# Two transformer layers on 8 cores: output and second feed-forward products by token tile, stack transfers from three queues, and a new table of the planner

## The chip, the cores and the metric

The kernel runs on the 8 cores of one Trainium2 chip. Each core works on 2 of the 16 sequences by itself; the cores exchange nothing. The metric is the device time of one execution in microseconds (us), that of the slowest core. Two times that differ by less than 2% are called the same.

## The reference

The reference applies two layers to x (16 sequences, 256 tokens, 256 features) with a context of the same shape. Each attention has 16 heads of 16 features; the feed-forward width is 1024. Cut to what matters:

```python
# layer 0: x attends to the context; q, k, v by one 16x16 matrix for every head
attn = softmax(where(mask == 0, -1e20, q @ k.T) / sqrt(256)) @ v
x = layernorm(attn @ w_out + b_out + x) * g1 + beta1
x = layernorm(relu(x @ w_ff1 + b_ff1) @ w_ff2 + b_ff2 + x) * g2 + beta2
# layer 1: norms first; self attention with a mask of 256 x 256, then attention to the context
h = layernorm(x) * ln1_g + ln1_b;  x = x + mha(h, h, h, mask)
h = layernorm(x) * ln2_g + ln2_b;  x = x + mha(h, ctx, ctx)
h = layernorm(x) * ln3_g + ln3_b;  x = x + relu(h @ ff_w1 + b1) @ ff_w2 + b2
```

## The kernel before

**Stages.** A core has two sequences, which the code calls lanes (s = 0, 1). There are three attentions, l = 0 (layer 0), l = 1 (self attention) and l = 2 (context attention of layer 1), and two feed-forwards, 0 behind attention 0 and 1 at the end. Tokens are cut into TT = 2 tiles of 128.

**One attention.** Products that need more precision than one pass gives are made of a high and a low part. q and k (L1104) come out of PE transposed; ACT writes the high part (L890) and DVE the low one (L985). Both are then copied by DMA into q_stack and k_stack, 128 rows in which several heads and the parts lie interleaved: two transfers for q's high part and one for its low part, four and two for k (`fill_stack`, L683 and L689). A score product contracts over such a stack. It is made twice: once to get each row's maximum ("max", PE L1143 with the mask's bias from L1134 at l=1, DVE L1005), and once transposed for the exponential ("exp", PE L1148, ACT L924). In between DVE joins and negates the maxima, PE transposes them, ACT copies them (nmT, L898), and a DMA puts them into a row of q_stack (L721). pv (PE L1295) multiplies the probabilities with v and a column of ones. DVE divides ("oc": transpose L1031, reciprocal L1036, normal_t L1038, transpose L1045).

**Behind an attention.** o (PE L1255) is the output product, 8 matmuls over both token tiles into one PSUM bank; DVE adds the residual (y, L1051, 128x512), then "ls" makes statistics of both tiles (L1059, L1066). "lr" is POOL's: it adds epsilon (vare, L812) and takes the power −1/2 (L815). "ln" (DVE L1092) makes hx, "th" (PE L1213) transposes it, ACT applies the gain (turned, L904), and DVE makes the two parts of hT (L990, L992). ff1 (PE L1104, ACT L912) and ff2 (PE L1274, 32 matmuls, and again L1051) follow. Behind feed-forward 0 there are two norms, one after the other ("lz" L1075 and L1089 belong to the first).

**Other work.** POOL issues the loads of weights and inputs (L793), splits the weights into parts (L777, L779) and makes residual terms (rx L804 and L807, rs L826 and L834). A load may wait for a gate, named in `AFTER`.

**Order.** No engine's order is written by hand. A planner (`merge`) places every step on the engines that it uses, by a table of costs (`COSTS`), and chooses by the longest tail plus a table of numbers (`BONUS`); `HELD` and `LANDS` add that a buffer is held or an input has landed. What it places on an engine is that engine's program (`BY`). Where the plan leaves PE idle, `WARMERS` puts dummy bf16 products into a free PSUM bank (L1155). PSUM has 2 banks for the dense products, 4 for scores, 2 for pv; a product waits until the bank's last user has been read.

The stack transfers before, where SP has all parts of q and k but two sets that ACT has:

```python
elif kind in ("stq", "stk"):
    fill_stack(sp, step, (1,) if step[:2] in (("stk", 0), ("stq", 1)) else (0, 1))
```

## Time and profile before

| | us |
|---|---|
| median of 3 runs | 255.04 |
| the runs | 251.97, 255.04, 255.96 |
| the profiled execution | 254.99 |
| its span on the slowest core, first to last instruction | 251.7 |
| spans of the eight cores | 244.6 to 251.7 |
| PE busy in the span | 223.7 |
| DVE, ACT, POOL busy in the span | 150.7, 90.1, 77.5 |

The profile is one execution, recorded on the slowest core. The span leaves out the 3.3 us of the execution that lie before its first and after its last instruction. Busy time counts instructions of an engine, warm-up products among PE's. A wait is the time in which an engine had its next instruction at hand and something else was not done. "PEclk" or the clock of a stretch is the share of TensorE's full speed that was granted. Times in the timeline count from the start of the span.

### The profile page before, as it was taken

How to read it: one execution, taken by the hardware profiler on the slowest of the kernel's cores; microseconds unless marked ns; L12 is line 12 of the kernel's file. 1: busy time of each engine (PE TensorE's matmuls, PEld its weight loads, DVE VectorE, ACT ScalarE, POOL GpSimd, SP SyncE). 2: the span in 40 equal slices, each digit the busy share in tenths (PEclk: the TensorE clock that was granted, in tenths of full speed). 3: DMA queues.
4: the chain of work that ended last, by engine and by line, in shares of the span. 5: the costliest groups of instructions: out<-in, count | busy, mean ns of one | idle time of the engine just before them, and what ended most of it. 6: DMA issues, size and time to landing. Idle time of an engine off the chain costs nothing. (4 is left out here: it accounts for less than half of the span.)

```text
span 251.7 us, 3874 instructions; the slowest of 8 cores (244.6 to 251.7 us)
## 1 busy us (share of the span) xinstructions
PE 223.7 (89%) x1444; PEld 155.7 (62%) x1444; DVE 150.7 (60%) x304; ACT 90.1 (36%) x182; POOL 77.5 (31%) x130
## 2 busy tenths in 40 slices
PE   5889479979899969679979999997999999899994
PEld 2334245647588959355646757765745666588973
DVE  7449366985732742846987485467998946551101
ACT  5231403766340330111116434741233495431320
POOL 8032429462967386596000002003000003030000
PEclk9799958999999999959999999999999999999999
DMA  5686774370001402813900000405230000000101
GB/s 136 197 256 164 186 264 169 88 222 1 10 0 13 175 3 86 270 60 88 304 30 4 5 5 16 115 8 188 65 128 5 3 4 3 0 0 3 42 0 42
DMA packets 11666, 21.11 MB, mean 84 GB/s; under 512 B 1564, under 2 KB 6636, under 8 KB 11392
## 3 DMA queue, kind: packets, MB, share of 16 engines
q1 hardware_dynamic: 7504, 9.38, 12.2%
q0 software_dynamic: 2096, 9.11, 11.9%
q10 hardware_dynamic: 2048, 2.38, 3.3%
q8 instruction: 11, 0.18, 0.3%
q14 instruction: 7, 0.06, 0.1%
HBM read 10.45 MB, written 0.52 MB: 44 GB/s over the span
## 5 line engine op out<-in xcount | busy, mean ns | idle before, releaser
L1005 DVE TENSOR_REDUCE m_tok<-score_ps 128x2 f32<-128x512 f32 x96 | 59.2, 685 | 18.1 <-PE score_ps L1143 18.0
L924 ACT ACTIVATE probs<-score_ps 128x512 f32<-128x512 f32 x96 | 50.3, 605 | 49.9 <-PE score_ps L1148 49.4
L1143 PE MATMUL score_ps<-k_stack,q_stack 128*128 128x512 f32 x96 | 44.6, 528 | 8.0 <-DMA q_stack<-qT 7.6
L1155 PE MATMUL dense_ps<-warm_in 128*128 128x512 bf16 x121 | 40.4, 434 | 2.2 <-DVE warm_in L930 1.0
L1148 PE MATMUL score_ps<-q_stack,k_stack 128*128 128x256 f32 x192 | 41.1, 334 | 0.4
L812 POOL TENSOR_SCALAR vare<-mv 128x2 f32<-128x2 f32 x10 | 2.2, 219 | 113.7 <-DVE mv L1066 113.7
L1148 PEld LDWEIGHTS score_ps<-q_stack,k_stack 128*128 128x128 f32 x192 | 30.4, 191 | 8.4 <-ACT probs L924 2.6
L1051 DVE TENSOR_TENSOR y<-dense_ps,res 128x512 f32<-128x512 f32 x10 | 6.9, 692 | 40.4 <-PE dense_ps L1274 28.3
L1143 PEld LDWEIGHTS score_ps<-k_stack,q_stack 128*128 128x128 f32 x96 | 18.9, 203 | 16.3 <-issue 8.7
L1274 PE MATMUL dense_ps<-ff_w,hid 128*128 128x256 f32 x128 | 28.4, 380 | 0.4 <-ACT hid L912 0.4
L1274 PEld LDWEIGHTS dense_ps<-ff_w,hid 128*128 128x128 f32 x128 | 24.2, 190 | 4.2 <-issue 0.8
L912 ACT ACTIVATE hid<-dense_ps,col 128x256 f32<-128x256 f32 x32 | 13.4, 470 | 34.8 <-PE dense_ps L1104 34.8
L1104 PE MATMUL dense_ps<-hT,ff_w 128*128 128x256 f32 x192 | 25.3, 287 | 0.3 <-DVE hT L992 0.3
L1295 PE MATMUL pv_ps<-probs,v_ones 128*32 128x256 f32 x384 | 25.4, 390 | 0.0
L1104 PEld LDWEIGHTS dense_ps<-hT,ff_w 128*128 128x128 f32 x192 | 23.8, 188 | 1.6 <-DVE hT L992 0.5
L1155 PEld LDWEIGHTS dense_ps<-warm_in 128*128 128x128 bf16 x121 | 11.8, 107 | 19.5 <-issue 10.2
L1295 PEld LDWEIGHTS pv_ps<-probs,v_ones 128*32 128x32 f32 x384 | 10.5, 111 | 9.4 <-issue 3.2
L1255 PE MATMUL dense_ps<-o_w,attn 128*128 128x256 f32 x48 | 11.7, 387 | 2.9 <-DVE attn L1045 2.9
L1134 PE MATMUL score_ps<-bias_qk,ident_bf 128*128 128x512 bf16 x32 | 12.4, 387 | 1.7 <-DMA q_stack<-qT 1.5
L1092 DVE TENSOR_SCALAR hx<-y,mv,rstd 128x256 f32<-128x256 f32 x16 | 10.4, 689 | 5.0 <-POOL rstd L815 5.0
L904 ACT ACTIVATE turned<-dense_ps,gain 128x256 f32<-128x256 f32 x16 | 8.2, 566 | 13.6 <-PE dense_ps L1213 13.6
L1134 PE MATMUL score_ps<-bias_kq,ident_bf 128*128 128x512 bf16 x32 | 12.4, 389 | 0.0
(93 smaller groups left out, 254.1 us busy)
## 6 DMA issues: line engine op xcount, KB each, us to landing
q_stack<-qT SPq DMA_DIRECT2D x14, 256.0 KB, 2.5
k_stack<-kT SPq DMA_DIRECT2D x24, 128.0 KB, 2.4
ff_w<-in_ff POOLq DMA_DIRECT2D x4, 512.0 KB, 7.2
ff_w<-in_ff POOLq DMA_DIRECT2D x2, 1024.0 KB, 7.1
ff_w<-in_qkv POOLq DMA_DIRECT2D x2, 768.0 KB, 6.5
k_stack<-ctxT ACTq DMA_DIRECT2D x8, 128.0 KB, 3.8
row<-in_rows POOLq DMA_DIRECT2D x2, 512.0 KB, 7.0
q_stack<-qT ACTq DMA_DIRECT2D x4, 256.0 KB, 3.3
```

The costliest lines, as they stand in the source:

```text
L912: last = nc.scalar.activation(hid[:, m], d[:, f], ACT.Relu, bias=col[:, c:c + 1])
L924: nc.scalar.activation(probs[:, use % 2, 2 * kt + k::4], score_ps[:, BANK[step]], ACT.Exp, scale=HD ** -0.5).then_inc(probs_ready.sem, 1)
L1005: nc.vector.tensor_reduce(m_tok[:, s, hs, t, j::HSLOTS], score_ps[:, BANK[step]], AX.X, ALU.max).then_inc(max_taken.sem, 1)
L1092: last = nc.vector.tensor_scalar(hx[:, s, t], y[:, s, t], mv[:, s, t, 0:1], rstd[:, s, t:t + 1], ALU.subtract, ALU.mult)
L1104: mm = nc.tensor.matmul(ps, w(a, k), mov(b, k), start=(n == 0 and k == 0), stop=(n == 2 and k == FT - 1))
L1134: nc.tensor.matmul(bank_, ident_bf[:], bias.to_broadcast([P, 2, S]), start=True, stop=False)
L1143: return nc.tensor.matmul(bank_, q_stack[:, s, slot, P * t:P * t + P], k_stack[:, s, slot], start=(l != 1), stop=True)
L1148: mm = nc.tensor.matmul(bank_[:, h], k_stack[:, s, slot, h, P * kt:P * kt + P], q_stack[:, s, slot], start=(l != 1), stop=(l != 1 or h == 1))
L1155: nc.tensor.matmul(into.rearrange("p a (b q) -> p (a b) q", q=P), warm_in[:, 0], warm_in[:].to_broadcast([P, 4, P]), start=True, stop=True)
L1255: mm = nc.tensor.matmul(d[:, t], attn[:, s, f, P * t:P * t + P], o_w[:, l, f], start=(f == 0), stop=(f == FT - 1))
L1274: mm = nc.tensor.matmul(d[:, t], hid[:, k, P * t:P * t + P], ff2_w[:, l, k], start=(k == 0), stop=(k == NF - 1))
L1295: mm = nc.tensor.matmul(pv_ps[32 * j:32 * j + 32, turn % PV_BANKS, g % 2], v_ones[:, s, kt, SLOTS * h + 2 * g + k, :], probs[:, PROBS[l, s ...
```

## The change

The output product, ff2, the residual addition and the norm's steps become one step for each token tile, each with a PSUM bank of its own; the epsilon addition moves from POOL to DVE. The steps q, k, ct (context), th, m1 (mask) and nm are cut in two, so that the high and the low part, or an addition and its DMA, have places of their own in the order. The stack transfers are cut by part: k's high part on SP (skh, 4 transfers), its low part on POOL (skl, 2), q's high part on ACT (sqh, 2), its low part on SP (sql, 1). The five loads that waited for lane 0's first maxima wait for lane 1's low q part. POOL sets the mask rows of k_stack at l=0, and behind l=0 q_stack's mask rows are cleared in place of k_stack's. The tables are new; the warm-ups go from 121 to 96, some of them into score banks.

```diff
-HELD = [(("ff1",), ("ff2",)), (("q",), ("stq",)), (("k",), ("stk",))]
+HELD = [(("ff1",), ("ff2",), TT), (("q",), ("sqh", "sql"), 2), (("k",), ("skh", "skl"), 2)]
...
-         "rows0": ("nm", 0, 0, 0), "x0": ("nm", 0, 0, 0), "x1": ("nm", 0, 0, 0),
-         "ff1_00": ("nm", 0, 0, 0), "ff1_01": ("nm", 0, 0, 0), "ff2_0": ("nm", 0, 0, 1), "rows1": ("pv", 0, 0, 1),
+         "rows0": ("sql", 0, 1), "x0": ("sql", 0, 1), "x1": ("sql", 0, 1),
+         "ff1_00": ("sql", 0, 1), "ff1_01": ("sql", 0, 1), "ff2_0": ("sn", 0, 0, 1), "rows1": ("pv", 0, 0, 1),
...
+BONUS = {('cl', 0, 0): -51, ('cl', 0, 1): -246, ('ct', 0, 0): 122, ('ct', 0, 1): -1, ('ctx0', 0): -28,
...
-                    elif kind in ("stq", "stk"):
-                        fill_stack(sp, step, (1,) if step[:2] in (("stk", 0), ("stq", 1)) else (0, 1))
+                    elif kind in ("sql", "skh"):
+                        fill_stack(sp, step)
...
+                    elif kind == "skl":
+                        fill_stack(pool, step)
...
-                    elif kind in ("stq", "stk"):
-                        fill_stack(act, step, (0,))
+                    elif kind == "sqh":
+                        fill_stack(act, step)
...
-                        pool.wait_ge(stats.sem, stats.after(("ls", l, s)))
-                        nc.gpsimd.tensor_scalar(vare[:, s], mv[:, s, :, 1], EPS, None, ALU.add
-                                                ).then_inc(eps_added.sem, 1)
-                        pool.wait_ge(eps_added.sem, eps_added.after(step))
+                        pool.wait_ge(stats.sem, stats.after(("ls", l, s, TT - 1)))
                         nc.gpsimd.tensor_tensor(rstd[:, s], vare[:, s], minus_half[:], ALU.pow
...
-                        nc.vector.tensor_tensor(y[:, s], d, res[:, s], ALU.add).then_inc(ev.sem, 2)
+                        t = step[3]
+                        nc.vector.tensor_tensor(y[:, s, t], d[:, 0], res[:, s, t], ALU.add).then_inc(ev.sem, 2)
...
+                        nc.vector.bn_stats(st[:, s, t], y[:, s, t]).then_inc(stats_part.sem, 1)
                         dve.wait_ge(stats_part.sem, stats_part.after(step))
...
+                        last = nc.vector.bn_aggr(mv[:, s, t], st[:, s, t])
+                        if t == TT - 1:
+                            last.then_inc(averaged.sem, 1)
...
+                            nc.vector.tensor_scalar(vare[:, s], mv[:, s, :, 1], EPS, None, ALU.add).then_inc(stats.sem, 1)
...
-                                               lambda: m == 0 and ready(("th", 3 * l, s)))
+                                               lambda: m == 0 and lower_part((3 * l, s)))
...
-                        for t in range(TT):
-                            for k in range(NF):
-                                mm = nc.tensor.matmul(d[:, t], hid[:, k, P * t:P * t + P], ff2_w[:, l, k],
-                                                      start=(k == 0), stop=(k == NF - 1))
+                        t = step[3]
+                        for k in range(NF):
+                            mm = nc.tensor.matmul(d[:, 0], hid[:, k, P * t:P * t + P], ff2_w[:, l, k],
+                                                  start=(k == 0), stop=(k == NF - 1))
```

The order on two engines, each before and after.

On SP, from the setting of k_stack's row of ones on (rows, ctxT, qT and nmT are the sources of the transfers, `x3` their number), before:

```order
L709 DMA k_stack<-rows 2x8x256 x2
L742 DMA k_stack<-rows 1x8x256 x2
L689 DMA k_stack<-ctxT 16x8x256 x2
L683 DMA q_stack<-qT 32x4x512 x3
L709 DMA k_stack<-rows 2x8x256 x2
L742 DMA k_stack<-rows 1x8x256 x2
L689 DMA k_stack<-ctxT 16x8x256 x2
L721 DMA q_stack<-nmT 4x4x256
L683 DMA q_stack<-qT 32x4x512 x3
```

and after:

```order
L751 DMA k_stack<-rows 2x8x256 x2
L743 DMA k_stack<-ctxT 16x8x256 x4
L737 DMA q_stack<-qT 32x4x512
L743 DMA k_stack<-ctxT 16x8x256 x4
L774 DMA q_stack<-nmT 4x4x256
L737 DMA q_stack<-qT 32x4x512
L774 DMA q_stack<-nmT 4x4x256 x2
```

SP no longer has the mask rows and q's high part; it has k's high part of both lanes (four each), and lane 1's low q part stands behind the DMA of lane 0's first maxima. On POOL the two low pairs of k (k_stack<-ctxT) now stand behind the clearing of lane 1's k_stack and four transfers of rows, the second pair also behind lane 0's context load.

On PE, from lane 0's k and q product of l=1 on (hT,qkv_w is the k or q product, consts,hx lane 1's th, bias_qk and k_stack,q_stack a maximum), before:

```order
L1104 MATMUL dense_ps<-hT,qkv_w 128x256 x24
L1155 MATMUL dense_ps<-warm_in 128x512 x15
L1213 MATMUL dense_ps<-consts,hx 128x128 x4
L1155 MATMUL dense_ps<-warm_in 128x512 x6
L1104 MATMUL dense_ps<-hT,qkv_w 128x256 x12
L1134 MATMUL score_ps<-bias_qk,ident_bf 128x512
L1143 MATMUL score_ps<-k_stack,q_stack 128x512
```

and after:

```order
L1158 MATMUL dense_ps<-hT,qkv_w 128x256 x24
L1210 MATMUL score_ps<-warm_in 128x512 x13
L1282 MATMUL dense_ps<-consts,hx 128x128 x4
L1210 MATMUL dense_ps<-warm_in 128x512 x4
L1189 MATMUL score_ps<-bias_qk,ident_bf 128x512
L1198 MATMUL score_ps<-k_stack,q_stack 128x512
```

Eight maxima start with the last two rows in both kernels. Lane 1's k product, which stood ahead of them, now stands behind the eight. On DVE the new order also puts a whole normalisation of lane 1's heads (L1031 to L1045) between the two parts of hT for lane 0's first ff1, where they stood next to each other.

## Rows read from the trace of the kernel before

**Rows 1.** The page: busy us by engine, share of the span, instructions.

```profile
PE 223.7 (89%) x1444; PEld 155.7 (62%) x1444; DVE 150.7 (60%) x304; ACT 90.1 (36%) x182; POOL 77.5 (31%) x130
```

**Rows 2.** Groups of instructions: busy us, mean ns, idle before, its releaser.

```profile
L1155 PE MATMUL dense_ps<-warm_in 128*128 128x512 bf16 x121 | 40.4, 434 | 2.2 <-DVE warm_in L930 1.0 <-ACT hid L912 0.5 <-DVE kT L985 0.4
...
L1051 DVE TENSOR_TENSOR y<-dense_ps,res 128x512 f32<-128x512 f32 x10 | 6.9, 692 | 40.4 <-PE dense_ps L1274 28.3 <-PE dense_ps L1255 11.2 <-issue 0.9
...
L1038 DVE TENSOR_TENSOR normal_t<-pv_t,inverse 128x256 f32<-128x256 f32 x12 | 8.7, 728 | 0.4
...
L998 DVE TENSOR_TENSOR v_ones<-dense_ps,row 128x256 f32<-128x256 f32 x8 | 3.0, 418 | 4.1 <-PE dense_ps L1104 4.0
```

**Rows 3.** Waits of PE, from the trace: us in total, times, longest.

```profile
PE score_ps L1143 <- DMA q_stack<-qT: 7.6, 3, 5.0
PE dense_ps L1213 <- DVE hx L1092: 5.6, 3, 2.9
```

**Rows 4.** Busy PE, PEld, DVE, ACT, POOL by stretch; clock, DMA share, GB/s.

```profile
28.00:33.00 5.00, 0.06 (x1) 0.00 (x0) 0.00 (x0) 0.77 (x3) 0.00 (x0) 0.94 0.98 211
35.00:40.00 5.00, 5.00 (x27) 2.32 (x26) 4.34 (x9) 0.00 (x0) 3.76 (x7) 0.58 0.68 241
128.80:174.80 46.00, 44.22 (x346) 31.04 (x347) 29.86 (x67) 20.82 (x42) 4.40 (x8) 1.00 0.14 40
174.80:207.30 32.50, 31.83 (x216) 19.84 (x217) 27.38 (x55) 14.65 (x31) 0.34 (x1) 1.00 0.15 48
```

**Rows 5.** Timeline 23.5 to 34: start, us, engine, line, operation, [idle before].

```profile
23.77 1.85 SPq L683 DMA_DIRECT2D q_stack<-qT  x3
...
26.80 1.09 POOL L793 DMA_DIRECT2D ff_w<-in_ff  x2
...
33.11 1.19 PE L1143 MATMUL score_ps<-k_stack,q_stack 128*128 128x512 f32 x2 [5.05 <-DMA q_stack<-qT]
```

**Rows 6.** DMA issues: KB each, median us from issue to landing.

```profile
k_stack<-kT SPq DMA_DIRECT2D x24, 128.0 KB, 2.4
ff_w<-in_ff POOLq DMA_DIRECT2D x4, 512.0 KB, 7.2
...
y<-in_x POOLq DMA_DIRECT2D x2, 256.0 KB, 8.3
```

**Rows 7.** Timeline from 8 to 16.5.

```profile
10.05 0.60 ACT L885 ACTIVATE qT<-dense_ps 128x512 fp32r<-128x512 f32 x1 [2.70 <-issue]
...
15.75 0.93 PE L1143 MATMUL score_ps<-k_stack,q_stack 128*128 128x512 f32 x3 [0.95 <-DMA q_stack<-qT]
```

**Rows 8.** Timeline from 51 to 57.

```profile
52.12 3.64 DVE L1038 TENSOR_TENSOR normal_t<-pv_t,inverse 128x256 f32<-128x256 f32 x1
...
56.38 0.89 PE L1255 MATMUL dense_ps<-o_w,attn 128*128 128x256 f32 x3 [1.70 <-DVE attn L1045]
```

**Rows 9.** Timeline from 82 to 92, the norm behind lane 0's ff2.

```profile
83.43 0.75 DVE L1059 BATCH_NORM_STATS2 st<-y 128x6 f32<-128x256 f32 x2
...
84.63 0.22 POOL L812 TENSOR_SCALAR vare<-mv 128x2 f32<-128x2 f32 x1 [3.59 <-DVE mv L1066]
...
91.23 0.63 PE L1213 MATMUL dense_ps<-consts,hx 128*128 128x128 f32 x4 [2.22 <-DVE hx L1092]
```

**Rows 10.** Timeline from 97.5 to 115, up to the first maximum of l=1.

```profile
98.42 3.22 PE L1104 MATMUL dense_ps<-hT,qkv_w 128*128 128x256 f32 x24
...
101.15 4.56 SPq L689 DMA_DIRECT2D k_stack<-kT  x6
...
106.41 0.57 SPq L683 DMA_DIRECT2D q_stack<-qT  x1
...
108.40 1.08 PE L1213 MATMUL dense_ps<-consts,hx 128*128 128x128 f32 x4 [2.95 <-DVE hx L1092]
...
111.49 3.04 PE L1104 MATMUL dense_ps<-hT,qkv_w 128*128 128x256 f32 x12
...
114.37 0.39 PE L1134 MATMUL score_ps<-bias_qk,ident_bf 128*128 128x512 bf16 x1
```

More of the change, by code:

```diff
@@ L267, in opens_turn, with opens @@
     return x[0] == "pv" and x[3] % 2 == 0
+def opens(x):
+    taken = []
+    if is_dense(x):
+        taken.append(("dense", (x[0] + "l", *x[1:]) if x[0] in ("q", "k") else x))
+    if is_score(x):
+        taken.append(("score", x))
+    if opens_group(x):
+        taken.append(("probs", ("pv", *x[1:4])))
+    if opens_turn(x):
+        taken.append(("turn", ("oc", x[1], x[2], x[3] // 2)))
+    return taken
 def phase(x):
-    if x[0] in ("ff1", "ff2") or x[0] == "th" and x[1] in (0, 3) or x[0] in ("ls", "lr", "lz", "ln", "rs"):
+    if x[0] in ("ff1", "ff2") or x[0] in ("th", "tc", "tl") and x[1] in (0, 3) or x[0] in ("ls", "lr", "lz", "ln", "rs"):
         return 3 + (x[1] > 2 if x[0] not in ("ff1", "ff2") else x[1])
@@ L299, in merge @@
 def merge(streams):
-    placed, done, freed, ring, owner, latest, out = {}, {}, {}, {}, {}, {}, []
-    groups, turns = [], []
+    placed, done, freed, owner, given, latest, out = {}, {}, {}, {}, {}, {}, []
+    taken = {buffer: [] for buffer in SIZES}
     streams = [list(steps) for steps in streams]
@@ L330, in start @@
             return None
-        ready = [done[y] for y in needed(x)] + [LANDS.get(x, 0.0), ring.get(ring_of(x), (0.0,))[0]]
-        for n, (first, last) in enumerate(HELD):
+        ready = [done[y] for y in needed(x)] + [LANDS.get(x, 0.0)]
+        for n, (first, last, count) in enumerate(HELD):
             if x[0] in first:
@@ L370, in merge @@
         done[x] = now
-        for n, (first, last) in enumerate(HELD):
+        for n, (first, last, count) in enumerate(HELD):
             if x[0] in first:
@@ L692, in build, with set_ones @@
+        def set_ones(eng, s):
+            eng.wait_ge(k_zeroed[s], 1)
+            for h in range(HALVES):
+                own = HROWS * h + R_ROWS + PARTS * R_MAX
+                eng.dma_start(k_stack[own:HROWS * h + HROWS:PARTS * LOW_ROW, s, :, h].bitcast(F32),
+                              rows[0:2, ONES:ONES + 1].bitcast(F32).to_broadcast([2, SLOTS, S])
+                              ).then_inc(k_ones_set[s], 16)
         with nc.Block() as blk:
@@ L876, in _ @@
                         act.wait_ge(dense_full.sem, dense_full.after(step))
-                        for other in range(LANES):
-                            before = (q_stacked if kind == "q" else k_stacked)[other]
+                        for before in (q_stacked if kind == "q" else k_stacked).values():
                             left = before.last(step, lambda x: kind == "q" or x[1] > 0)
@@ L973, in _ @@
                                                 ).then_inc(mask1_step, 1)
-                    elif kind in ("q", "k"):
-                        dve.wait_ge(ev.sem, ev.after(step, part=1))
-                        dst = qT if kind == "q" else kT
+                    elif kind in ("ql", "kl"):
+                        made = (kind[0], l, s)
+                        d, ev = product(made), evac(made)
+                        dve.wait_ge(ev.sem, ev.after(made, part=1))
+                        dst = qT if kind == "ql" else kT
                         if l == 0:
@@ L1156, in warm_up, with bank_left, spare_bank @@
                                          warm_in[:].to_broadcast([P, 4, P]), start=True, stop=True)
+                def bank_left(x):
+                    left = max_taken if x[0] == "max" else probs_ready if x[0] == "exp" else evac(x)
+                    pe.wait_ge(left.sem, left.after(x))
+                def spare_bank(step):
+                    later = BY["tensor"][BY["tensor"].index(step):]
+                    nexts = [next(filter(kind, later), None) for kind in (is_dense, is_score)]
+                    now = STARTS[step] - WARM_US * (WARMERS[step] + 1)
+                    return next((x for x in nexts if x and (x not in BEFORE or FREED[BEFORE[x]] < now)), None)
                 pe.wait_ge(warm_ready, 1)
```

499 lines of the change are left out of this document (263 added, 236 removed), and 65 rows, old and new, of the table BONUS.

## The prediction

> **What bounds the kernel now.** The page comes first. Its list of engines has PE busy for 223.7 of the span's 251.7 us, 89% [rows 1], which looks like a kernel that is bound by matmuls. The page's groups of instructions take that back: 40.4 us of it are 121 warm-up products that nobody reads [rows 2], so some 183 us are real, and PE has holes that the warm-ups cover. The waits say of what kind: 7.6 us in three waits for the q stack to land, 5.0 of them in one, and 5.6 us for normalised tokens, hx [rows 3]. A table of busy time by stretch then tells the limits apart. From 128.8 to 174.8 PE works 44.2 of 46.0 us, so only less matmul helps there. From 174.8 to 207.3 DVE has 27.4 of 32.5 us and PE's share holds warm-ups: DVE sets the pace. From 28 to 33 all five engines stand still together, and the DMA engines are full, 0.98 [rows 4]. What the change can take back lies there and in the norm chains, so mostly in the first 115 us.
>
> **1. The hole at 28.** SP issues lane 1's three q transfers from 23.77 to 25.62. A stack transfer from SP lands 2.4 us after its issue, which would be 28.0. But PE gets its first matmul of lane 1 at 33.11, after 5.05 of waiting. In between POOL issues five loads, the last two at 26.80, and the two loads of x among them need 8.3 us [rows 5, 6]. So these loads stand in the stack's way. The change lets rows0, x0, x1, ff1_00 and ff1_01 start only when lane 1's low q part has landed, so that lane 1 can start at about 28.4. A wait of 0.3 stays: **−4.8**, or −2 if the low q part, now behind SP's four k transfers, is late itself. A second bill hangs on it. From 35 to 40, behind the hole, PE was busy all the time at a granted clock of 0.58, so at 1.2 GHz for most of it [rows 4]; at 2.4 GHz the same work takes 2.9 us: **−2.1**. The price is that those loads start some 3 us later, and POOL's weight splits with them. They are hidden by the second lane's maxima and exponentials; without that cover they cost up to 3.
>
> **2. The start.** ACT issues four k transfers ahead of lane 0's q drain, which comes at 10.05 after 2.70 of issuing; the first score follows at 15.75 [rows 7]. Now ACT issues q's high pair, SP k's four and POOL the low pair. The most to gain is 2.70. The most to lose is what a late pair on POOL costs, the 7.2 us of its ff_w loads less 2.4 [rows 6], so 4.8. The pair is a small copy like SP's, and only POOL's clearing of a stack and four transfers of single rows stand ahead of it: I take half of the gain, **−1.3**.
>
> **3. The normalisation at 52.** One normal_t takes 3.64 us; all twelve take 8.7, so the other eleven 0.46 each. PE then waits 1.70 for attn [rows 2, 8]. POOL's rx additions run through that very time. In the new order rx stands right behind its loads and ahead of the splits, so it is over before lane 0's heads are normalised: **−1.7**, or 0 if another POOL addition meets one there.
>
> **4. Halves by token tile.** Each 128x512 addition (692 ns) becomes two of 128x256; the nearest row for one is v_ones, a 128x256 addition out of PSUM with 418 ns [rows 2]. Ten become twenty: 10 × (2 × 418 − 692) = 1.4 us more on DVE, hidden where PE or ACT sets the pace. In return the first half's addition and statistics run while PE still makes the second half. Behind a product stay 0.42 for the addition instead of 0.69, and 0.38 instead of 0.75 for the statistics; the epsilon addition (0.22 on POOL) goes to DVE, and one hand-over from POOL to POOL goes [rows 9]. One norm gets some 0.8 to 1.2 shorter. Behind lane 0's ff2, PE waited 2.22 for the norm before its th at 91.23: **−1.2**, with 0 as the other end if th finds lane 1's products still in front. Behind lane 1's ff2 the gain is in step 5. At the end of the program the chain from o to ff1 gets about 0.5 shorter and the last addition 0.3, and the split products 0.2 longer: **−0.6**. There is a loss too: ff1's high part may now start before the low part of hT is made, and in the new order DVE does a whole normalisation of lane 1's heads between the two, so PE stands in its middle: between 0.3 and 1.9, I take **+0.8**.
>
> **5. The turn to self attention.** PE does lane 0's k and q from 98.42. SP issues six k transfers from 101.15 on, 4.56 us of issuing, and the last q at 106.41, so with 0.57 and 2.4 lane 0 is complete at 109.4. The first maximum comes only at 114.37: lane 1's th (108.40, after 2.95 of waiting for hx), six warm-ups and lane 1's k product stand ahead of it, the last with 3.04 us for twelve matmuls where 24 had taken 3.22, so at half clock [rows 10]. Now SP has four k transfers and the last q, POOL two, ACT two, and eight maxima stand ahead of that k product. From the end of ff2 at 98.4 to the first maximum the old kernel needed 16.0. The new one needs the norm of lane 1 (the old th began 10.0 after ff2's end; less 1.2: 8.8), th and its warm-ups (about 1.5), and 0 to 3 until the stack has landed and DVE has cast hT: 10.3 to 13.3. I take 11, **−5.0**; ends −7 and 0. The k product isn't gone, but lies beside DVE's maxima afterwards.
>
> **6. The later stages.** Lane 1's last o and k products, some 1.6 and 1.5 us, leave the end of the stage where PE is full: −3.1. They land in the stage where DVE is full [rows 4], and with them DVE gets two additions, the statistics, hx twice and a low part of k, eight operations of about v_ones' size, some 3.3 us, of which its gaps of 5 us hold little, since the maxima wait for one another: +3.1. Together **0**, from −3 to +3.
>
> The sum: −4.8 −2.1 −1.3 −1.7 −1.2 −0.6 +0.8 −5.0 + 0 = −15.9. The profiled execution took 254.99 us (its span and 3.3 around it), and the median of the runs is 255.04, the same. That gives 239.1; for waits of a new order that no row of the old one can show I round up to **240.0**.
>
> **The rivals.** *Issue time only.* The three queues feed the same transfer engines, and if the parts of a stack hinder each other as loads and stack did at 28 [rows 4, 5], a stack lands hardly sooner than before. Then step 2 is 0 and step 5 gets back only the place of the k product, 3.0 at full clock less what lies beside it, say −2: 239.1 + 1.3 + 3.0 = 243.4. For it speaks the full DMA share at 28; against it that SP alone was busy with issuing for 4.56 us. The Trainium skill, "DMA: Bandwidth & Descriptors", section "Issuing engines are not separate DMA queues", says that all issuers share one set of engines and that several of them save only sequencer time; the 0.98 from 28 to 33 agrees, and by that rule the time is the 243.4.
> *The holes come back elsewhere.* The order is planned from a table of costs. The old holes at 28 and 52 were of a kind that such a table doesn't hold (a transfer beside loads, DVE beside POOL). Two new ones of 3 to 4 us, each with a stretch at half clock behind it of 2, and step 6 at +3: 239.1 + 10 + 3 = 252.
> *Slower: POOL as a stack queue.* The low pair of k goes out on POOL, whose own transfers took 7.2 to 8.3 us where SP's k needs 2.4 [rows 6]. If the pair needs 7.2, each of the six stackings is 4.8 late, 28.8 in all: 268. It decides from 2.7 per stacking, where the gain of 16 is gone. For it: POOL works its queue in order, and in the first 100 us it is seldom free. Against it: these rows are large reads from HBM, the pair is a small copy, and no other load but lane 0's context and ff2_1 stands just ahead of one. The Trainium skill, "SBUF — State Buffer", tells of a "DVE blocks DMA" trap: a DMA issued from GpSimd can starve while VectorE holds the port that both share. No row of the kernel before shows it, since POOL's transfers there are loads; by that rule the time lies between 240 and the 268.
>
> **How the numbers follow.** The sum: 0.52. Issue time only: 0.18. Holes elsewhere: 0.18. POOL late: 0.12, of which a full 7.2 in all six 0.05. A measurement of this kernel can tell about 2% from no change, 249.9 to 260.1 us. Faster by more: 0.52 + 0.18, a third of the holes (0.06) and the mildest part of POOL's case (0.03): 0.79. Within 2%: the rest of the holes and some of POOL's case, 0.15. Slower: 0.06. The range starts at the sum with the good ends of steps 5 and 6 (239.1 − 2 − 3) and of step 2 (−1.4), 232.7, and a little more for products that the full clock shortens elsewhere, 231; it ends at the holes' 252. What lies outside is 0.12 above and some 0.06 below.
>
> **What would show it.** Step 1: PE's wait for lane 1's stack is under 1 us, the clock stays full to 45, and lane 0's first o comes at 46 to 48 instead of 56.38. Step 3: no normal_t over 1 us before 60. Step 5: the first l=1 maximum is at 97 to 100. Step 6: the stage from the first l=2 maximum to its first o takes about 35 us. The prediction is wrong if the k pair on POOL lands later than 4 us after its issue, if PE's waits for stacks are still over 6 us in all, or if new stretches at half clock appear.

## The result, and the profile after

The changed kernel took 256.38 us (median), the kernel before 253.94 on the same chip: ratio 1.011, 95% interval 1.008 to 1.014. These medians are of all twenty executions of each kernel, and the ratio is of those in the faster of the chip's two states. So it is 1.1% slower, the same by this document's 2%, where 240.0 us, 5.9% faster than the profiled 254.99, had been forecast, with a range from 231 to 252. The profiled execution took 254.7 us, 0.3 less than the one before, but its span of 253.2 is 1.5 longer; what follows compares the spans.

First the page: busy us by engine, and the granted clock in 40 slices of 6.3 us.

```profile
PE 219.1 (87%) x1419; PEld 155.1 (61%) x1419; DVE 150.2 (59%) x324; ACT 89.6 (35%) x182; POOL 85.9 (34%) x138
...
PEclk9967999889799999977999999997999999999999
```

PE does 4.6 us less than in [rows 1], and its warm-ups alone 8.3 less (32.1 in 96, where [rows 2] has 40.4), so the other products take 3.7 more. The time in the span in which PE stands idle grew by 6.1 us, from 28.0 to 34.1: the holes didn't shrink. The waits of PE say which ones are new, against [rows 3]:

```profile
PE score_ps L1198 <- DMA q_stack<-qT: 7.9, 2, 5.2
PE score_ps L1203 <- DMA q_stack<-nmT: 5.1, 3, 4.6
PE dense_ps L1282 <- DVE hx L1147: 4.8, 3, 2.4
PE dense_ps L1158 <- DVE hT L1050: 4.0, 2, 2.2
```

The q stack costs as much as before (7.9 against 7.6), hx hardly less (4.8 against 5.6), and two waits are new: for nmT, the negated maxima on their way into q_stack, and for the low part of hT. The starts of five products on PE cut the span into six stages (us, slowest core of each kernel):

| stage | before | after | change | forecast |
|---|---|---|---|---|
| start to first score | 15.75 | 17.08 | +1.3 | −1.3 |
| to lane 0's first o | 40.6 | 36.5 | −4.1 | −8.6 |
| to lane 0's first ff2 | 19.2 | 22.8 | +3.7 | +0.8 |
| to the first l=1 maximum | 38.8 | 34.8 | −4.0 | −6.2 |
| to o of l=1 | 37.1 | 40.7 | +3.6 | 0 |
| to the end | 100.2 | 101.3 | +1.1 | −0.6 |

Two gains of 4 each are there, where they were forecast, and each is given back in the stage behind it. (The eight cores, at the end of this section, make the first of them smaller.) The first of the two, from 28 to 50 (start, us, engine, line, operation, idle before):

```profile
28.57 0.68 DVE L1035 TENSOR_TENSOR qT<-dense_ps,qT 128x512 fp32r<-128x512 f32 x1
...
29.33 0.57 SPq L737 DMA_DIRECT2D q_stack<-qT  x1
...
31.97 1.17 PE L1198 MATMUL score_ps<-k_stack,q_stack 128*128 128x512 f32 x4
...
32.73 1.13 POOL L840 DMA_DIRECT2D y<-in_x  x2
...
33.85 1.62 POOL L840 DMA_DIRECT2D ff_w<-in_ff  x3
...
36.27 0.54 POOL L840 DMA_DIRECT2D row<-in_rows  x1 [0.80 <-PE pv_ps L1366]
...
41.25 0.56 SPq L774 DMA_DIRECT2D q_stack<-nmT  x1
...
49.00 1.23 PE L1203 MATMUL score_ps<-q_stack,k_stack 128*128 128x256 f32 x5 [4.61 <-DMA q_stack<-nmT]
```

The hole of [rows 5] is gone: lane 1's first maximum starts without a wait. It starts at 31.97, though, 1.1 us earlier than the 33.11 of before and not at 28.4, because DVE makes the low q part (28.57) behind all sixteen maxima of lane 0; before, it came between the two eights, and SP had issued it by 25.62. And the gated loads, seven by now, run from 32 on; lane 1's nmT, 16 KB issued at 41.25, is used only at 49.00, 7.75 later. The stretches (columns as in [rows 4]) show the same hole in its new place: no engine but DVE and POOL works, the DMA share is full ahead of it, and the low clock follows it.

```profile
10.00:15.00 5.00, 1.89 (x9) 0.69 (x7) 0.00 (x0) 1.91 (x1) 1.43 (x3) 1.00 0.97 268
...
28.00:33.00 5.00, 5.00 (x42) 3.35 (x40) 3.81 (x11) 4.78 (x10) 0.82 (x2) 1.00 0.16 59
35.00:40.00 5.00, 5.00 (x40) 3.47 (x33) 4.80 (x10) 2.96 (x7) 2.37 (x4) 1.00 0.94 265
40.00:45.00 5.00, 4.39 (x42) 1.92 (x41) 4.90 (x9) 1.70 (x5) 4.82 (x9) 1.00 0.95 277
45.00:49.00 4.00, 0.00 (x0) 0.00 (x0) 2.85 (x7) 0.00 (x0) 3.71 (x7) 1.00 0.58 151
50.00:55.00 5.00, 5.00 (x36) 3.86 (x35) 0.20 (x1) 3.39 (x8) 2.61 (x5) 0.73 0.27 81
...
171.45:209.89 38.44, 36.16 (x235) 23.75 (x235) 30.23 (x65) 15.13 (x33) 3.25 (x5) 0.96 0.13 43
```

Behind it, ff1 of lane 0 stands twice, the second time for the low part of hT; DVE normalises lane 1's heads in between (timeline from 63 to 67):

```profile
63.60 0.71 PE L1158 MATMUL dense_ps<-hT,ff_w 128*128 128x256 f32 x4 [0.71 <-DVE hT L1047]
...
64.11 0.25 DVE L1094 RECIPROCAL inverse<-pv_t 128x16 f32<-128x16 f32 x1
...
66.49 2.07 PE L1158 MATMUL dense_ps<-hT,ff_w 128*128 128x256 f32 x8 [2.18 <-DVE hT L1050]
```

The second gain, the turn to self attention, answers to [rows 10]:

```profile
106.64 1.19 POOL L743 DMA_DIRECT2D k_stack<-kT  x2 [0.75 <-DVE kT L1041]
...
111.25 0.38 PE L1189 MATMUL score_ps<-bias_qk,ident_bf 128*128 128x512 bf16 x1 [0.94 <-DMA k_stack<-kT]
...
114.97 0.63 PE L1158 MATMUL dense_ps<-hT,qkv_w 128*128 128x256 f32 x4
...
117.42 1.98 PE L1158 MATMUL dense_ps<-hT,qkv_w 128*128 128x256 f32 x8 [1.82 <-DVE hT L1050]
...
118.36 0.60 POOL L840 DMA_DIRECT2D ff_w<-in_ff  x1 [0.41 <-POOL ff_w L824]
```

The first maximum is 3.1 earlier than before. POOL had been idle for 0.75 before it issued the low pair of the k stack, since DVE had not yet made kT's low part. Then lane 1's k product stands in its middle for hT's low part, which DVE makes behind the eight maxima, and the 1 MB load of ff2_1 starts beside lane 1's stack.

One more thing shows only when all eight cores are read. Here are spans and clocks of the kernel before,

```profile
core 3: 248.4 us, clock 0.979
core 4: 244.6 us, clock 0.986
...
core 7: 251.7 us, clock 0.964
```

and this is lane 1's first maximum in the kernel before on its core 4:

```profile
29.45 0.94 PE L1143 MATMUL score_ps<-k_stack,q_stack 128*128 128x512 f32 x3 [2.40 <-DMA q_stack<-qT]
```

On the eight cores before, this wait is 2.10 to 5.05, and lane 0's first o starts at 51.05 to 53.24 on five of them, at 55.55 to 56.38 on three. The wait of 5.05 in [rows 3] is the worst of the eight. After the change the same o starts at 51.58 to 54.92, and the wait for nmT is 3.0 to 5.6 on every core. Lane 1's first maximum starts at 29.45 to 33.11 before and at 31.17 to 32.77 after, later than before on five of the eight. So the first gain is mostly the worst core's: from the first score to lane 0's o the median core needs 37.1 us before and 36.2 after, 0.9 less and not 4.1. The second shows on the median core too: 2.6 less up to the first l=1 maximum, and 4.4 more behind it.

### The profile page after: what moved, and what is told of

Same layout as the page of the kernel before. It is cut to its first block, busy times and chain, and to the rows that moved or that the text cites. A ratio compares the mean times of both kernels' runs of the same rounds, so it can differ in the third digit from the quotient of the medians.

```text
span 253.2 us, 3881 instructions; the slowest of 8 cores (248.7 to 253.2 us)
## 1 busy us (share of the span) xinstructions
PE 219.1 (87%) x1419; PEld 155.1 (61%) x1419; DVE 150.2 (59%) x324; ACT 89.6 (35%) x182; POOL 85.9 (34%) x138
## 4 chain that ended last, share of the span: by engine, by line
PE 38%; issue 17%; DVE 7%; POOL 6%; DMA 3%; ACT 2%; ACTq 0%; DVEq 0%; POOLq 0%
PE dense_ps L1158 11%; PE dense_ps L1345 7%; PE score_ps L1189 5%; PE pv_ps L1366 4%; PE score_ps L1198 3%; PE score_ps L1203 3%; PE dense_ps L1326 3%; DVE m_tok L1063 3%; DMA q_stack<-qT 2%; POOL qkv_w L824 2%; DMA k_stack<-kT 1%; POOL rstd L869 1%; POOL qkv_w L822 1%; DVE hx L1147 1%; ACT hid L966 1%
## 5 line engine op out<-in xcount | busy, mean ns | idle before, releaser
L869 POOL TENSOR_TENSOR rstd<-vare,minus_half 128x2 f32<-128x2 f32 x10 | 7.5, 754 | 105.7 <-DVE vare L1126 105.7
L1203 PEld LDWEIGHTS score_ps<-q_stack,k_stack 128*128 128x128 f32 x192 | 31.4, 199 | 12.0 <-DMA q_stack<-nmT 6.9
L1110 DVE TENSOR_TENSOR y<-dense_ps,res 128x256 f32<-128x256 f32 x20 | 8.5, 424 | 46.1 <-PE dense_ps L1345 22.1
L1198 PEld LDWEIGHTS score_ps<-k_stack,q_stack 128*128 128x128 f32 x96 | 19.8, 213 | 17.8 <-issue 11.4
L1210 PE MATMUL dense_ps<-warm_in 128*128 128x512 bf16 x73 | 26.3, 447 | 2.2 <-DVE qT L1035 1.1
L1158 PEld LDWEIGHTS dense_ps<-hT,ff_w 128*128 128x128 f32 x192 | 24.4, 194 | 5.2 <-DVE hT L1050 2.4
L1210 PEld LDWEIGHTS dense_ps<-warm_in 128*128 128x128 bf16 x73 | 7.2, 109 | 13.7 <-issue 7.7
L944 ACT ACTIVATE kT<-dense_ps,col 128x256 fp32r<-128x256 f32 x8 | 3.4, 471 | 31.2 <-PE dense_ps L1158 31.2
L824 POOL TENSOR_TENSOR ff_w<-ff_w 128x256 fp32r<-128x256 f32 x16 | 12.2, 763 | 1.3
```

Of the source, the lines that this page charges most:

```text
L824: nc.gpsimd.tensor_tensor(lo, raw, hi.bitcast(F32), ALU.subtract).then_inc(split_lo.sem, 1)
L869: nc.gpsimd.tensor_tensor(rstd[:, s], vare[:, s], minus_half[:], ALU.pow).then_inc(rstd_ready.sem, 1)
L1158: mm = nc.tensor.matmul(ps, w(a, k), mov(b, k), start=(n == 0 and k == 0), stop=(n == 2 and k == FT - 1))
L1198: return nc.tensor.matmul(bank_, q_stack[:, s, slot, P * t:P * t + P], k_stack[:, s, slot], start=(l != 1), stop=True)
L1203: mm = nc.tensor.matmul(bank_[:, h], k_stack[:, s, slot, h, P * kt:P * kt + P], q_stack[:, s, slot], start=(l != 1), stop=(l != 1 or h == 1))
L1210: nc.tensor.matmul(into.rearrange("p a (b q) -> p (a b) q", q=P), warm_in[:, 0], warm_in[:].to_broadcast([P, 4, P]), start=True, stop=True)
```

## The experiments

Each is the changed kernel with some steps moved. `put(engine, x, behind)` takes step x out of an engine's program and sets it behind another:

```python
def put(engine, x, behind):
    BY[engine].remove(x)
    BY[engine].insert(BY[engine].index(behind) + 1, x)
```

My theory after the result: the change only moved the collisions of big loads with small transfers, and its order makes products wait for low parts. The rivals: the new cuts cost time by themselves, or the later stages (DVE) hold the end whatever happens early. Ratios are to the kernel before, which was run beside each of them on the same chip, with the 95% interval in brackets. The changed kernel's is 1.011. Medians of different runs can come from different chips, so kernels are compared by their ratios. Starts of products are those of each run's slowest core, unless others are named.

**e1, two of the seven loads later.**

```diff
+put("gpsimd", ("load", "ff2_0", 0), ("split", "ff1_01", 0, 3))
+put("gpsimd", ("load", "rows1", 0), ("load", "ff2_0", 0))
```

> The changed kernel, in which only POOL's order differs: the loads of ff2_0 (1 MB) and rows1 (0.5 MB) stand behind the splits of ff1 instead of ahead of the residual additions rx. Theory A: the hole was moved, not removed; the loads now run beside the DMA that puts lane 1's first maxima into the stack (issued at 41.25, landed at 49), so PE's wait of 4.61 at 49 falls below 1.5, the stretch at a reduced clock behind it goes, lane 0's o comes at 48 to 50 instead of 53.6, and the time falls by 3 to 6 us. Rival B: the small transfer is late for another reason, or rx, the splits and the ff1 loads hold lane 0's o anyway: the wait may shrink, but o stays within 1 us of 53.6 and the time within 1 us.

251.97 us, ratio 0.994 [0.990, 0.999]. The wait for nmT is gone from the list, and lane 0's o starts at 48.77. Its stretch, where the changed kernel had 0.00 of PE:

```profile
45.00:50.00 5.00, 4.42 (x38) 3.37 (x39) 3.31 (x8) 3.72 (x8) 4.68 (x10) 1.00 0.04 11
```

The collision is real and costs 1.7%, some 4.3 us. Not all of the gain arrives: new stretches at a granted clock of 0.78 and 0.87 lie between 55 and 65, and lane 0's ff2 starts only 3.7 earlier.

**e11, the gate undone.** The five loads wait again for lane 0's first maxima, as before the change.

```diff
-pool.wait_ge(q_stacked["sql", gate[2]].sem, q_stacked["sql", gate[2]].after(gate))
+pool.wait_ge(max_rows[0][0].sem, max_rows[0][0].after(("sn", 0, 0, 0)))
```

> This is the changed kernel with the wait of the five loads undone and nothing else: rows0, x0, x1, ff1_00 and ff1_01 wait again for lane 0's first maxima to have landed in q_stack (some 27.8) instead of for lane 1's low q part (32.2). Theory A (the gate only moves the collision): the loads run from about 28 into lane 1's low q part, whose issue is at 29.3; lane 1's first maximum comes at 34.5 to 37 instead of 31.97, PE's wait of 4.6 for lane 1's maxima at 49 shrinks to under 1.5, o(0,0) is at 53 to 55 (53.58), and the time lies within 1.5 us of the changed kernel's, 255 to 257.5. Rival B (the gate holds its gain, and the wait at 49 has another cause): wait at 49 still over 3 and the time 258.5 or more. Rival C (the gate is a loss by itself, since the splits come later): 253.5 or less.

266.56 us, ratio 1.056 [1.047, 1.065]. The time is rival B's, and my theory that the gate gains nothing falls. The wait for nmT at 49 is gone on all cores, though, as theory A had it, so that wait does hang on the gate. The old hole is back, and larger than it ever was:

```profile
27.45 1.13 POOL L840 DMA_DIRECT2D y<-in_x  x2
...
28.86 0.57 SPq L737 DMA_DIRECT2D q_stack<-qT  x1
...
38.81 1.62 PE L1198 MATMUL score_ps<-k_stack,q_stack 128*128 128x512 f32 x3 [7.24 <-DMA q_stack<-qT]
```

and the stretch behind it:

```profile
33.00:38.00 5.00, 0.00 (x0) 0.00 (x0) 0.00 (x0) 0.00 (x0) 0.00 (x0) 0.64 0.82 283
```

All eight cores wait 3.8 to 7.3 there. In the new order the low q part is issued at 29, behind all sixteen maxima of lane 0 on DVE, so the old gate lets the loads of x go 1.4 ahead of it. The gate is worth 4.4% to the new order; the forecast had counted it as a gain over the old one.

**e2, lane 1's k transfers held back at the start.**

```diff
+if step == ("skh", 0, 1):
+    sp.wait_ge(q_stacked["sql", 0].sem, 16)
 fill_stack(sp, step)
```

> The changed kernel, in which SP issues lane 1's four high k transfers only when lane 0's low q part has landed. Theory A: at the start the second lane's stack runs beside the first lane's, so q needs 6.1 us to land; without that company the first score comes at 14 to 15.5 instead of 17.08, and the time falls by 1 to 3 us unless a later wait takes it. Rival B: q is late because of its own late issue at 10.86 and the input loads: the first score stays at 16.5 to 17.1 and lane 1's first maximum comes later than 31.97.

255.8 us, 1.011 [1.005, 1.016]; the first score at 17.01 after 3.62 of waiting. The DMA share from 10 to 15 is 0.89 where the changed kernel had 0.97 and the kernel before 0.80:

```profile
10.00:15.00 5.00, 4.79 (x18) 1.71 (x16) 1.29 (x2) 3.10 (x4) 1.19 (x2) 0.81 0.80 255
```

Theory A falls, and the first score is where rival B had it. What is left is lane 0's own nine transfers and the loads beside them, which keep the DMA engines busy. That they delay one another is concluded by exclusion and was not tested; nor was the order of the nine.

**e3, the low parts right behind the high ones.**

```diff
+put("vector", ("tl", 0, 0), ("tc", 0, 0))
+put("vector", ("tl", 1, 1), ("tc", 1, 1))
```

> The changed kernel, in which DVE makes the low part of hT right behind the high part at two places (lane 0 ahead of ff1, lane 1 ahead of its k product of l=1), not behind a head normalisation or eight maxima. Theory A: the two waits for hT's low part (2.18 and 1.82) go, with the stretch at clock 0.66 from 65 to 70, and the distance from lane 0's o to its ff2 falls from 22.8 to 19 to 21; the time falls by 2 to 4 us. Rival B: PE is no bound there, the normalisation of lane 1's heads and its o are late in return: the distance stays above 22 and the time within 1 us.

256.51 us, 1.010 [1.004, 1.016]. From o to ff2 lane 0 needs 18.8 instead of 22.8, and the first l=1 maximum comes at 108.10. Then, on the slowest core, PE waits 4.46 for nmT, beside the load of ff2_1 issued at 115.38:

```profile
126.99 0.61 PE L1198 MATMUL score_ps<-bias_kq,ident_bf 128*128 128x512 bf16 x1 [4.46 <-DMA q_stack<-nmT]
...
113.00:128.00 15.00, 10.46 (x64) 7.49 (x63) 10.01 (x23) 2.06 (x5) 3.57 (x7) 0.92 0.62 172
```

The second line is the stretch from 113 to 128. The stage from the first l=1 maximum to o takes 45.6 us on this core; on some others it takes 38.6 to 39.0, and the median span is 247.4 us where the changed kernel's is 250.3. The waits for the low parts are real. The time gains nothing from their removal while the slowest core meets the next collision.

**e4, the first tile's statistics behind its own addition.**

```diff
+for l, made in enumerate((("o", 0), ("ff2", 0), ("ln", 1), ("o", 1), ("o", 2))):
+    for s in range(LANES):
+        put("vector", ("ls", l, s, 0), (*made, s, 0))
```

> The changed kernel, in which DVE takes the statistics of the first token tile right behind the first half of each addition (or of the first norm), not behind the second half. Theory A: the split gives its gain only with this order; behind lane 0's ff2 the way from the product's end at 83.4 to th at 91.9 falls from 8.4 to 7.4 to 7.9, behind lane 1's ff2 likewise, and the time falls by 0.5 to 2 us. Rival B: the way is set by what comes behind the statistics (the power on POOL, the second norm, DVE beside POOL), and th moves by less than 0.3.

254.71 us, 1.001 [0.996, 1.007], 1% under the changed kernel; the norm behind lane 0's ff2 takes 7.8 instead of 8.4, as expected. By the same measure the kernel before took 8.8. The planner's order had put both additions ahead of the first statistics, so cutting the addition gave no overlap there.

**e5: the edits of e1, e3 and e4 together.**

> The changed kernel with three of the edits before together: ff2_0 and rows1 loaded behind ff1's splits, hT's low part made right behind the high one at two places, statistics of the first tile right behind its addition. Theory A: each removes a wait on the path up to the first maximum of l=1, and they add up to there: lane 0's o at 48 to 50, the first maximum of l=1 at 101 to 105 (111.25 before the edits). Behind it a second transfer of 1 MB (ff2_1, issued near 110) meets lane 1's stack and the first maxima's DMA, so PE's waits there grow to 3 to 6 us and the time falls by 4 to 8 us only, to 248 to 252. Rival B: the gains don't add, PE is bound elsewhere up to there: the first maximum of l=1 at 107 or later.

252.28 us, 0.994 [0.990, 0.998], no better than e1 alone: the first l=1 maximum at 107.14, and then

```profile
114.05 0.60 POOL L856 DMA_DIRECT2D ff_w<-in_ff  x1 [0.41 <-POOL ff_w L840]
...
115.95 0.69 SPq L790 DMA_DIRECT2D q_stack<-nmT  x1
...
125.17 0.61 PE L1205 MATMUL score_ps<-bias_kq,ident_bf 128*128 128x512 bf16 x1 [4.87 <-DMA q_stack<-nmT]
```

By its threshold for the maximum this is rival B, on the slowest core. The second half of theory A came as expected: ff2_1 meets lane 1's small transfers, the wait is 4.87, and the time stays near 252. This place of the loss suggested the next run.

**e6: e5 with ff2_1's load later.**

```diff
+put("gpsimd", ("load", "ff2_1", 0), ("rs", 3, 0))
```

> The kernel of the run before, in which also POOL's load of ff2_1 stands behind the residual term of l=1 (some 45 us later). Theory A: loads that run beside small transfers are what eats the gain: PE's waits for the maxima's DMA (nmT) and for lane 1's stack in l=1 fall by 3 to 6 us against that run, and the time is 243 to 248. Rival B: PE or DVE is the bound in l=1, so a wait that goes comes back as another: within 1.5 us of the run before.

247.78 us, 0.980 [0.973, 0.986]: 2.0% faster than before and 3.1% faster than the changed kernel. The interval lies clear of no change, and on both sides of 2%. PE's wait for nmT is gone, and lane 0's o of l=1 starts at 144.76 (151.37 in e5). From 113 to 128 it has

```profile
113.00:128.00 15.00, 14.66 (x96) 9.44 (x95) 10.35 (x23) 5.98 (x14) 2.03 (x4) 1.00 0.35 108
```

where e3, with the load there, has PE busy for 10.46 us at a DMA share of 0.62. One load's place is worth 1.4% against e5, some 4 us.

**e7, lane 1's chain earlier at l=2.** o(1,1), its norm, v, th and q are moved ahead of or in among lane 0's maxima, on PE, ACT and DVE; the core of it:

```diff
+put("tensor", ("o", 1, 1, 0), ("pv", 1, 1, 3))
+put("tensor", ("v", 2, 1), ("nm", 2, 0, 0))
+put("tensor", ("th", 2, 1), ("v", 2, 1))
...
+put("vector", ("tc", 2, 1), ("max", 2, 0, 1, 2, 1))
```

> The changed kernel, in which lane 1's o product of l=1, its additions, statistics and norm stand ahead of, or among the first of, lane 0's maxima of l=2, and v, th and q of lane 1 follow earlier. Theory A: the l=2 stage (38.4 us from the first maximum to lane 0's o, 32.5 in the kernel before) is long because lane 1's chain o, norm, th, q, stack begins only there, so that its maxima start 25 us behind lane 0's; begun earlier, they start 2 to 4 us earlier (22 behind) and the stage takes 35 to 37. Rival B: DVE's additional work sets the stage's length, wherever it stands: the stage stays within 1 us of 38.4.

260.39 us, 1.026 [1.021, 1.030], slower. o came earlier, th did not:

```profile
169.54 3.24 PE L1349 MATMUL dense_ps<-o_w,attn 128*128 128x256 f32 x8 [2.23 <-DVE attn L1126]
...
176.96 0.72 DVE L1170 TENSOR_SCALAR hx<-y,mv,rstd 128x256 f32<-128x256 f32 x2
...
185.44 0.60 PE L1305 MATMUL dense_ps<-consts,hx 128*128 128x128 f32 x4
```

hx was ready by 178, th ran at 185.44 behind v and the transposed maxima on PE's queue. The l=2 stage took 40.6 us, where theory A expected 35 to 37 and rival B a stay within 1 of 38.4. Neither is met, and the question stays open.

**e8, k's low pair on SP instead of POOL.**

```diff
+BY["gpsimd"].remove(("skl", l, s))
+BY["sync"].insert(BY["sync"].index(("skh", l, s)) + 1, ("skl", l, s))
# for every l and s; the loop is left out here
```

> The changed kernel, in which k's low pair goes out on SP behind the high part, not on POOL. Theory A: POOL as a queue is neither the cause of the loss nor worth much (its pairs land 2.8 to 3.3 us after issue): the time stays within 1.5 us of the changed kernel's 256.4. Rival B: POOL's in-order queue delays the pair behind its splits: the first maximum of l=1 (111.25, with a wait of 0.94 for this pair) and of l=2 come over 1 us earlier. Rival C: SP's queue was the bound, and both come over 1 us later.

254.86 us, 1.007 [1.002, 1.011]. PE's wait for k_stack at l=1, 0.7 to 2.3 us on the eight cores of the changed kernel, is gone on all of them, and the first l=1 maximum comes at 106.28 (111.25). Of these 5.0 us 3.9 are there already at lane 0's ff2 (72.53 and 76.42), ahead of the pair; from there to the maximum e8 is 1.1 shorter, and 0.5 on the median core. So the pair on POOL costs at most about that much here, and not the 4.8 of the rival. POOL's queue isn't what held it: in the changed kernel POOL was idle before it issued this pair, waiting 0.70 to 0.75 us on every core for DVE's low part of kT. Why the pair is home sooner from SP was not tested.

**e9: e6 with POOL's power −1/2 of lane 0's first norm ahead of a split and four loads.**

```diff
+put("gpsimd", ("lr", 0, 0), ("split", "ff1_01", 0, 2))
```

> This is e6 with one step more moved: POOL takes the power -1/2 of lane 0's first norm (lr(0,0)) ahead of the last split of ff1's weights and of the four loads that stand behind it. In e6 the variance was ready at 52.3, POOL came to it at 56.28 behind a split and four loads, lane 0's first th began at 57.95 after 2.6 of waiting for hx. Theory A (POOL's queue sets that th): th at 55.5 to 56.5, the first l=1 maximum at 105 to 106.3 instead of 107.21, the kernel at 245.3 to 246.5 where e6 took 247.78. Rival B (something else stands right behind, lane 1's products or the weights' splits): th earlier, but first ff2 not more than 0.5 earlier than 73.76, and the time 247 to 248.3.

250.55 us, 0.994 [0.989, 0.999]: slower than e6, and outside what either theory expected for the time. th came at 55.60 as theory A had it, ff2 at 74.80 no earlier, as in rival B. Lane 1's norm, which was now ready earlier too, found POOL at the splits of qkv1, whose load had not landed:

```profile
64.52 0.17 DVE L1146 TENSOR_SCALAR vare<-mv 128x2 f32<-128x2 f32 x1
...
66.84 0.40 POOL L842 CAST qkv_w<-ff_w 128x256 fp32r<-128x256 f32 x1 [6.59 <-DMA ff_w<-in_qkv]
...
71.43 0.71 POOL L889 TENSOR_TENSOR rstd<-vare,minus_half 128x2 f32<-128x2 f32 x1
...
73.06 1.09 PE L1302 MATMUL dense_ps<-consts,hx 128*128 128x128 f32 x4 [5.62 <-DVE hx L1167]
```

The variance lay there for 6.7 us. The gain of 2.4 turned into a longer wait, with a granted clock of 0.83 from 70 to 80.

**e10: e9 with the edit of e8 as well, k's low pair on SP.**

> This is e9 with k's low part on SP instead of POOL, as in e8. Theory A (POOL's queue makes the pair late at l=1, and with the loads out of the way that gain is kept): PE's wait for k_stack<-kT, 2.1 in e6, is gone, the first l=1 maximum 1 to 2 us earlier than in e9, the kernel 1 to 2 us faster than e9, about 244 to 245. Rival B (PE fills that time with work that it has to do anyway, or SP's six issues delay q's low part as in the kernel before): within 0.7 us of e9.

251.31 us, 0.996 [0.992, 1.000]: 0.76 above e9 and nearest to rival B. The wait for k_stack is gone, q's parts are waited for instead (9.9 in five waits).

**e12: e9 with lane 1's power ahead of those splits.**

```diff
+put("gpsimd", ("lr", 0, 1), ("rs", 0, 0))
```

> This is e9 with one step more moved on POOL: the power -1/2 of lane 1's first norm (lr(0,1)) goes ahead of the first four splits of qkv1's weights. In e9 lane 1's variance was ready at 64.7, but POOL stood from 60.3 at splits whose load landed at 66.8, and took the power only at 71.43; PE waited 5.62 for hx before lane 1's first th at 73.06 (2.73 in e6). Theory A (e9 lost its gain in POOL's queue, which works in order, and in the clock behind that wait): lane 1's th at 66 to 68.5, lane 0's ff2 at 68.5 to 71 instead of 74.80, the first l=1 maximum at 103 to 105 instead of 109.15, the time 243 to 246 where e9 took 250.55 and e6 247.78. Rival B (ff2's own load or the matmuls ahead set that time): ff2 not more than 1 us earlier, 249 to 251. Rival C (the l=1 stage gives it back, as in e3 and e5): ff2 as in A, but a stack or a row of maxima is waited for by over 2 us behind 105, and the time is 247 or more.

249.08 us, 0.985 [0.979, 0.991]. Lane 0's ff2 starts at 71.02, 3.8 earlier, and on the slowest cores nothing of it reaches the first l=1 maximum, 109.00 where e9 has 109.15. That is nearest to rival C. (On the median core the maximum is 3.1 earlier, 104.80 and 107.88.) It is given back at the next norm, again with the power behind loads and a split on POOL:

```profile
88.59 0.63 PE L1303 MATMUL dense_ps<-consts,hx 128*128 128x128 f32 x4 [3.98 <-DVE hx L1168]
```

**e13: e12 with the next two powers ahead of loads and splits; e14: e13 with the edit of e8 as well.**

```diff
+put("gpsimd", ("lr", 1, 0), ("split", "qkv1", 0, 5))
+put("gpsimd", ("lr", 2, 0), ("load", "rows2", 0))
```

> This is e12 with the powers of lane 0's two norms behind ff2 (lr(1,0), lr(2,0)) moved on POOL: the first ahead of the loads of qkv2 and rows2, the second ahead of the first split of qkv2. In e12 they began at 81.01 (variance ready 79.67) and 86.19 (variance ready 84.28), and PE waited 3.98 for hx before th at 88.59. Theory A (POOL's queue, in order, gives the gains back): the wait for that hx falls to 1 to 2, th(1,0) 2 to 3 earlier counted from the end of lane 0's ff2, k and q of l=1 and the first l=1 maximum as well, 106 to 107; the time 246 to 247.5 where e12 took 249.08. Rival B (the l=1 stage or the clock holds the end): the first l=1 maximum earlier by under 1 us, or earlier and given back by a wait of over 2 for a row of maxima; 248.5 to 249.5.

> This is e13 with k's low pair on SP instead of POOL. Theory A (the pair is late because of POOL): the wait for k_stack before the first l=1 maximum, about 2 in e12, is under 0.5 and no other wait for a stack takes its place, the first l=1 maximum 1 to 2 earlier than in e13, the time 1 to 1.5 lower. Rival B (the transfers of one stack share the engines, so the last part of q is late instead): that wait goes to q_stack<-qT, and the time is within 0.7 us of e13's.

e13: 247.48 us, 0.982 [0.976, 0.987], at the end of what theory A expected for the time. That wait is gone, and k and q of l=1 start at 93.10 (97.46 in e12). The first maximum is only 1.5 earlier and later than expected, for two waits now hold it:

```profile
102.22 0.67 PE L1305 MATMUL dense_ps<-consts,hx 128*128 128x128 f32 x4 [3.08 <-DVE hx L1170]
...
107.51 0.58 PE L1212 MATMUL score_ps<-bias_qk,ident_bf 128*128 128x512 bf16 x1 [2.91 <-DMA k_stack<-kT]
```

e14: 249.0 us, 0.987 [0.981, 0.992]. The wait for k_stack goes, the one for hx grows to 6.18: no gain, and neither expectation fits. e6, e12, e13 and e14 have overlapping intervals; POOL's powers explain the waits, and what they are worth in time was not resolved. The best kernels, e6 and e13, are about 2% faster than before; clear of no change, but not clear of 2%.

## Why the prediction was wrong

**Step 1 (−4.8 −2.1) failed, on its price.** The hole at 28 went, as forecast; the cover did not hold. "They are hidden by the second lane's maxima and exponentials" was said of the loads' lateness, and the prediction did not ask which small transfer would be under way in their new place: lane 1's nmT, at 4.6 us and with the low clock behind it (0.73 from 50 to 55). e1, without that collision, is 1.7% faster. Two more errors made the gain too large. The start of lane 1 was taken from the old issue of q at 25.6, while in the new order DVE makes the low part at 28.57; the other end, −2, did allow for a late low part, but for another reason, SP's k transfers. And the 5.05 was the worst core's: on the median core the stage gains 0.9. The gate is needed in this order, since without it the time is 266.56 (e11). A low q part made earlier on DVE was not tried. A hole that comes back at 49 is the mechanism of the rival "the holes come back elsewhere", which got 0.18.

**Step 2 (−1.3) had the wrong sign**, +1.3. Issue time was saved, and the landings took it back: the DMA share from 10 to 15 was 0.97, where it had been 0.80. "Issue time only" was right here in kind, though it had 0 for this step. The Trainium skill's "DMA: Bandwidth & Descriptors" ("Issuing engines are not separate DMA queues") says that several issuers save only sequencer time, and this +1.3 agrees. e2 rules out lane 1's transfers as the cause; lane 0's own and the loads beside them are left, by exclusion and not by a test.

**Step 3 (−1.7) held.** The twelve normal_t take 6.1 us, against 8.7 in [rows 2], and PE waits for attn on no core, where it waited 1.7 on all of them before:

```profile
L1096 DVE TENSOR_TENSOR normal_t<-pv_t,inverse 128x256 f32<-128x256 f32 x12 | 6.1, 506 | 0.4
```

**Step 4.** The price of the cuts was right; twenty additions cost 1.6 more than the ten, forecast 1.4:

```profile
L1110 DVE TENSOR_TENSOR y<-dense_ps,res 128x256 f32<-128x256 f32 x20 | 8.5, 424 | 46.1 <-PE dense_ps L1345 22.1 <-PE dense_ps L1326 17.3 <-issue 6.7
```

Of the gain of 1.2 some 0.4 was there (PE's wait for that norm is 1.85 instead of 2.22), because it supposed that the first statistics run behind the first addition, and the order has them behind the second; e4 gets 0.6 more. The loss, +0.8, was seen and is 1.2 on the median core. On the slowest it is 3.7: PE waits 0.71 for hT's high part and 2.18 for its low one, and the granted clock from 65 to 70 is 0.66. The same wait for a low part at lane 1's k product, 1.82, was not in the sum (e3).

**Step 5 (−5.0) got 3.1 at the maximum and kept none of it.** "The k product isn't gone, but lies beside DVE's maxima afterwards" failed: it does not lie beside them but waits for hT's low part behind them. PE's busy time from this maximum to o of l=1 is 38.7 us instead of 35.1, so most of the 3.6 lost there is work that moved in and was not hidden. In e3 and e5, where the wait for the low part is gone, the load of ff2_1 beside nmT takes the gain on the slowest core; in e6, with this load moved too, the gain stays.

**Step 6 (0).** From l=1's o to l=2's first maximum the new kernel is 3.8 shorter, and the l=2 stage 5.9 longer, 38.4 instead of 32.5 [rows 4] and not "about 35". The sum, +2.1, is inside the range given. The reason given is half of it: DVE is busy for 30.2 us instead of 27.4, near the 3.3 that were forecast, but it also stands idle for 3.1 longer. e7 fits neither "lane 1's chain" nor "DVE"; what sets this stage stays open.

In all, the time lies 16.4 us above the forecast, and e6, which takes three loads out of the way and moves the low parts and the statistics, gives back 3.1%, about 8 of them. For the rest, the price taken from the worst core, the start and the l=2 stage, the account is read from the traces and not tested.

**The rivals.** "POOL as a stack queue" is refuted in its size: POOL's pairs land about as fast as SP's four (the page of the changed kernel, median us from issue to landing):

```profile
k_stack<-kT SPq DMA_DIRECT2D x16, 128.0 KB, 2.5
...
k_stack<-kT POOLq DMA_DIRECT2D x8, 128.0 KB, 2.8
```

The Trainium skill's "SBUF — State Buffer" tells of a "DVE blocks DMA" trap; no run here shows a POOL transfer starved by it. At l=1 the median pair landed 3.1 us after its issue and the latest 3.6, and what POOL waited for before it was DVE's low part of kT (e8).

Of the signs that the prediction named against itself, two came: waits for stacks of over 6 us in all (7.9 for q's parts alone) and new stretches at a low clock (0.73 from 50 to 55, 0.66 from 65 to 70).

## What to carry to other kernels

A gate on a load does not remove a collision, it chooses the next one: list each small transfer that will be under way in the load's new place, as far as the load runs. A step that becomes ready earlier gained nothing here while its engine's queue held a split or a load ahead of it (e9, e12); follow each gain to the next queue, and read the actual order there rather than the intent of the cut. Read a hole on all cores before pricing it: here the slowest core showed its worst size, 5.05 of 2.10 to 5.05, and the median core gained 0.9 where the slowest gained 4.1.

## What the runs showed of the hardware that was not expected

A transfer of 16 KB within the chip took 7.75 us from its issue to its use beside seven loads. One wait differs between cores of the same program by more than a factor of two (2.10 to 5.05 us). A POOL instruction of 0.71 us on a 128x2 tile decided a PE wait of 5.62 (e9): it stood behind splits whose load had not landed, and with the power ahead of them that wait is gone (e12).
